# A factorised interaction network on one core: four embedding buffers for two, and one add moved from GpSimd to VectorE

## What was changed

The ring of embedding buffers grows from two to four, one for each tile, so GpSimd waits for no buffer. The add into VS leaves GpSimd's stream and is put behind VectorE's two adds into VO. VectorE's loop over pairs of tiles, which ran once, is written out.

```diff
-EMB_RING = 2
+EMB_RING = 4
...
             for t in range(TILES):
-                if t >= EMB_RING:
-                    pool.wait_ge(et_ready, 2 * (t - EMB_RING + 1))
                 for f in range(F):
                     pool.indirect_dma_start(
...
-                if t == 1:
-                    pool.wait_ge(squares_act, QTR // WPB)
-                    pool.wait_ge(corrX_loaded[0], 16 * LOADS_HALF)
-                    pool.wait_ge(corrO_loaded, 16 * 4 * LOADS_QUARTER)
-                    nc.gpsimd.tensor_tensor(VS[:, :, :], VS[:, :, :], corrS[:, :, :], ALU.add).then_inc(v_squares, 1)
...
                     correct_own(0)
                     correct_own(1)
+                    dve.wait_ge(squares_act, QTR // WPB)
+                    nc.vector.tensor_tensor(VS[:, :, :], VS[:, :, :], corrS[:, :, :], ALU.add).then_inc(v_squares, 1)
...
             tile(0, 0, 16 * QTR, True)
-            tile(1, 1, 16 * QTR, False)
-            with dve.Fori(1, TILES // EMB_RING) as i:
-                for slot in range(EMB_RING):
-                    tile(i * EMB_RING + slot, slot, (i + 1) * (16 * QTR), False)
+            for t in range(1, TILES):
+                tile(t, t, 16 * QTR, False)
```

## The program it belongs to

```python
e = jnp.stack([tbl_0[ids[:, 0]], ..., tbl_31[ids[:, 31]]], axis=1)       # 512 x 32 x 32
x = e
for W in (W0, W1):                       # W0: 1024 x 128, W1: 4096 x 128
    z = jnp.einsum('bhd,bmd->bhmd', e, x).reshape(b, 32 * prev, 32)
    x = jnp.einsum('bpd,pj->bjd', z, W)
    res.append(x)
z = jnp.sum(jnp.concatenate(res, axis=1), axis=-1)                        # 512 x 256
h = jnp.maximum(jnp.concatenate([z, dense_ctx], axis=1) @ W_top1 + b_top1, 0.0)
h = jnp.maximum(h @ W_top2 + b_top2, 0.0)
y = h @ W_top3
```

## Where the time went without the edit

| | before |
|---|---|
| device time, median of 3 (lowest, highest) | 286.55 us (283.86, 287.97) |
| span of the profiled execution (no other time of it was recorded) | 285.7 us |
| TensorE busy | 220.9 us, 77% |
| ScalarE busy | 170.3 us, 60% |
| GpSimd busy | 166.1 us, 58% |
| VectorE busy | 147.2 us, 52% |
| chain that ended last, by engine | GpSimd 43%, SyncE's queue 16%, issue 12%, TensorE 12%, DMA 8%, ScalarE 7%, VectorE 2% |
| GpSimd's gathers: 128, mean | 1.262 us, 161.5 us in all |
| DMA queue of the gathers | 4096 packets, 4.4% of 16 engines' span |

### Profiler output for the unedited kernel

How to read it: one execution, slowest core, us unless ns; L and a number is a source line. 1 busy time by engine, 2 the same in 40 slices (tenths; PEclk the granted TensorE clock), 3 DMA queues, 4 the chain that set the end, 5 groups by cost and what they waited for, 6 DMA issues and landing times.

```text
span 285.7 us, 5670 instructions
## 1 busy us (share of the span) xinstructions
PE 220.9 (77%) x2332; PEld 187.4 (66%) x2332; DVE 147.2 (52%) x217; ACT 170.3 (60%) x363; POOL 166.1 (58%) x133
## 2 busy tenths in 40 slices
PE   2999970894857372799949996894999399859996
PEld 2433410884847272798839995783999288749995
DVE  2872403579182326999914039992220789803001
ACT  2366662899943000399997129999630699977002
POOL 4777877788797306898777779887777000000000
PEclk9999995597886857599998999997799989969999
DMA  6999984655422530000000000000000000000000
GB/s 167 279 260 278 281 230 103 150 182 133 124 105 96 153 120 25 9 0 12 12 15 16 14 14 0 7 7 14 12 15 14 2 0 0 0 0 0 0 0 0
DMA packets 29857, 20.33 MB, mean 71 GB/s; under 512 B 4449, under 2 KB 28641, under 8 KB 29362
## 3 DMA queue, kind: packets, MB, share of 16 engines
q1 hardware_dynamic: 25746, 18.03, 22.2%
q0 software_dynamic: 4096, 2.11, 4.4%
HBM read 11.74 MB, written 8.39 MB: 70 GB/s over the span
## 4 chain that ended last, share of the span: by engine, by line
POOL 43%; SPq 16%; issue 12%; PE 12%; DMA 8%; ACT 7%; DVE 2%; POOLq 0%
POOL emb L340 42%; SPq L268 8%; DMA corrS<-cross_scratch_quarter 5%; PE pair L628 3%; PE acc L676 3%; SPq L296 2%; SPq L291 2%; ACT T L385 2%; SPq L280 2%; SPq L243 2%; DMA emb<-tbl_in,idx 2%; POOL VS L348 2%; ACT E L360 1%; PE acc L688 1%; ACT T L387 1%
## 5 line engine op out<-in xcount | busy, mean ns | idle before, releaser
L340 POOL DMA_INDIRECT emb<-tbl_in,idx x128 | 161.5, 1262 | 41.1 <-issue 38.5
L628 PE MATMUL pair<-E,z 128*128 128x128 f32 x512 | 75.8, 309 | 36.9 <-ACT T L388 19.4
L628 PEld LDWEIGHTS pair<-E,z 128*128 128x128 f32 x512 | 69.4, 218 | 41.7 <-issue 24.5
L360 ACT COPY E<-ET 32x256 f32<-32x256 f32 x60 | 40.2, 670 | 45.8 <-DVE ET L495 45.2
L385 ACT COPY T<-sg 64x128 f32<-64x128 f32 x128 | 49.1, 384 | 13.9 <-PE sg L639 8.2
L505 DVE TENSOR_TENSOR z<-ET 128x256 f32<-128x256 f32 x64 | 39.9, 670 | 0.2
L517 DVE COPY T<-pair 64x256 f32<-64x256 f32 x32 | 18.9, 591 | 39.8 <-PE sg L639 28.5
L676 PE MATMUL acc<-T,VX 128*128 128x128 f32 x256 | 33.2, 293 | 6.9 <-DVE VX L482 6.9
L676 PEld LDWEIGHTS acc<-T,VX 128*128 128x128 f32 x256 | 32.1, 208 | 7.7 <-DVE VX L482 7.1
L509 DVE TENSOR_TENSOR z<-ET 128x512 f32<-128x512 f32 x32 | 35.5, 1110 | 0.0
L494 DVE STREAM_TRANSPOSE ET<-emb 128x256 f32<-128x256 f32 x16 | 6.8, 427 | 46.1 <-DMA emb<-tbl_in,idx 46.0
(11 more groups left out here) (87 smaller groups left out, 196.8 us busy)
## 6 DMA issues: line engine op xcount, KB each, us to landing
cross_scratch<-T SPq DMA_DIRECT2D x8, 512.0 KB, 5.7
w<-L_rec_W_in SPq DMA_DIRECT2D x8, 256.0 KB, 5.5
emb<-tbl_in,idx POOLq DMA_INDIRECT x128, 2.7
cross_scratch<-T SPq DMA_DIRECT2D x8, 256.0 KB, 5.5
corrX<-cross_scratch SPq DMA_DIRECT2D x4, 512.0 KB
cross_scratch_quarter<-corrX SPq DMA_DIRECT2D x4, 256.0 KB, 3.5
cross_scratch_quarter<-corrX SPq DMA_DIRECT2D x8, 128.0 KB, 3.3
corrX<-cross_scratch SPq DMA_DIRECT2D x4, 256.0 KB
```

The costliest lines, as they stand in the source:

```text
L340: pool.indirect_dma_start(out=emb[:, t % EMB_RING, f * D:(f + 1) * D], out_offset=None, in_=tables[f][:, :], in_offset=bass.IndirectOffset ...
L360: nc.scalar.copy(view(E, ring * UB * Q * F + q * F, [[Q * F, UB], [QTR, 4], [1, QTR]], (lo, hi)), view(ET, u * UB, [[1, UB], [EXT * BB, 4] ...
L628: last = nc.tensor.matmul(pair_ps[s][c][0:PAIRS, b * Q * F:(b + 1) * Q * F], z[:, ring, bb, s * PAIRS:(s + 1) * PAIRS], E[:, ring, bb, :], ...
```

## Measured

The edit saved 3.2% of the run time.

| | before | changed |
|---|---|---|
| device time, median of 4 runs each (lowest, highest) | 286.03 us (283.86, 287.97) | 277.27 us (275.43, 278.15) |
| ratio, 95% interval | | 0.9675 [0.961, 0.9741] |
| span of the profiled execution | 285.7 us | 275.9 us |

The kernel is 3.3% faster. Measured once more on another occasion, the changed kernel took 275.02 us where the kernel before took 285.35 us: 0.9618 [0.9542, 0.9695].

What follows compares the result with a forecast made beforehand. The prediction had GpSimd lead the chain from 95 us, with only TensorE's idle gaps ahead of tiles 2 and 3 reaching the end. Terms: 7.5 + 1 + 1.5 - 1 = 9 us gained, giving 277.5 us, range 273 to 283.

Steps and rivals of the forecast that it cites:

- GpSimd lead the chain from 95 us on: Before the change: GpSimd waits 14.08 us for corrections, adds VS in 4.41 us, starts tile 2's gathers only at 114.29 us.
- The idle time ahead of tiles 2 and 3: TensorE's gaps of 2.59 and 4.90 us before those tiles' products vanish as gathers start about 19 us earlier: 7.5 us gained.
- What follows behind the gaps: ScalarE spreads the first two units before the contraction ends, so emptying starts sooner: at most 1 us gained.
- The set-up: VO adds without GpSimd's add beside them end 2.0 us sooner; with the VS add hidden, 1 to 2 us gained.
- the VS add hides behind the VO matmuls: In the set-up, the VS add on VectorE, estimated at 1.15 us, is covered by the VO matmuls.
- The gathers beside the last corrections: Some 14 more gathers travel beside the last corrections: 5.5 us per engine at worst, counted as 1 us lost.
- The rival of the forecast: Gathers double the 15 us of the last correction load, shifting everything to 292 us; chance of slower 0.04.

## Looking back

### Why the prediction came out right, and which of its terms did not

**The main cause.** GpSimd took its instructions in order. Before the change it stood still for 14.08 us until the last corrections had landed, then spent 4.41 us on one add, and began tile 2's gathers 0.15 us behind it. The first of them came 20.6 us later than in the changed kernel, the last of tile 3 17.9 us later. TensorE had finished the contraction of the tile before and idled 2.59 and 4.90 us until the next tile's products could be formed. With the wait out of GpSimd's stream, these idle times are gone. The runs show it from both sides. With the add on VectorE but the gathers held back until that add was done, the kernel took 286.59 us, as before (286.03 us); its gathers began 6.2 us after the corrections had landed, for 4.7 us before, so undisturbed adds on VectorE could still be worth up to about 1.5 us. With the add on GpSimd but behind the twelfth gather of tile 2, where the corrections have landed, it took 275.01 us, as the changed kernel in its second measurement (275.02 us). Not the add's engine, but what stood behind its wait, was the cost.

The forecast had GpSimd lead the chain from 95 us on. In the kernel before, the chain stands on the last correction load first, and GpSimd takes over with its add:

```profile
94.51 15.04 DMA corrS<-cross_scratch_quarter
...
109.72 4.41 POOL VS L348
```

No term of the forecast hung on that: what it priced were TensorE's gaps, not the 14 us.

**The idle time ahead of tiles 2 and 3: forecast 7.5 us, held.** Both gaps closed in full. That 9.29 and 9.32 us of VectorE's waits before are worth only 2.59 and 4.90 us was the right reading: the gap counts on the engine that has work ready and sets the end.

**What follows behind the gaps: forecast at most 1 us, measured 2.4 us.** From the end of tile 1's contraction the kernel took 114.0 us before and 104.1 us after, 9.9 us less, of which the gaps are 7.5 us. The rest was mis-sized. One part is the one the forecast named, ScalarE having spread the first two units ahead. In the kernel before, and then in the changed one, the second unit of tile 2 starts so:

```profile
180.62 2.05 PE L628 MATMUL pair<-E,z 128*128 128x128 f32 x16 [1.26 <-ACT T L388]
```

```profile
176.97 2.05 PE L621 MATMUL pair<-E,z 128*128 128x128 f32 x16 [0.31 <-ACT T L381]
```

The wait fell from 1.26 to 0.31 us, 0.95 us, because ScalarE began to empty the first unit 2.6 us after the start of tile 2's products (171.69 to 174.29 us) for 3.6 us before (174.32 to 177.96 us). The other part was not in the forecast: TensorE came back from its 4.90 us of idling at the lower clock. The first 16 products of tile 3 (stretch, its length, TensorE's busy time, granted clock, DMA share, GB/s), before:

```profile
228.19:231.58 3.39, 3.38 (x20) 0.58 0.00 0
```

and in the changed kernel, where they follow the contraction without a gap:

```profile
219.82:221.77 1.95, 1.95 (x22) 1.00 0.00 0
```

3.39 us at a granted clock of 0.58, mostly at 1.2 GHz, for 1.95 us at 1.00, which is 2.4 GHz: 1.44 us more. The gap of 4.90 us so cost 6.3 us; behind the gap of 2.59 us ahead of tile 2 the granted clock was 1.00. The Trainium skill ("TensorE: Matmul & The Clock Gate", section "Part 1: The HAM clock gate") tells of a clock that falls when TensorE idles and comes back only once it has been at work again; the two rows agree with that. The length of a gap alone does not settle the clock behind it: with four buffers and the add back between GpSimd's gathers, a gap of 2.84 us was followed by products at a granted clock of 0.57, and with the gathers held back until the add into VS was done, one of 3.22 us by products at 1.00.

**The set-up: forecast 1 to 2 us gained, measured none at the end of tile 1.** The adds into VO ran in 4.62 us for 6.64 us, as forecast. But the step "the VS add hides behind the VO matmuls" looked at TensorE alone. On VectorE the add of 1.23 us stands ahead of tile 1's transposes, so these began at 115.22 us for 116.31 us, only 1.1 us earlier, and ScalarE, which spreads from them, too. TensorE began tile 1 at 122.38 us for 124.40 us, and had finished its contraction at 171.85 us for 171.73 us. Of the lead of 2.0 us ScalarE took about 1.0 us back: TensorE waited 1.26 us for it ahead of the second unit, for 0.40 us before. The second unit before, and then changed:

```profile
129.76 2.05 PE L628 MATMUL pair<-E,z 128*128 128x128 f32 x16 [0.40 <-ACT T L388]
```

```profile
128.68 2.05 PE L621 MATMUL pair<-E,z 128*128 128x128 f32 x16 [1.26 <-ACT T L381]
```

The last unit took the other 1.0 us: after a wait for ScalarE of about 4.2 us in both kernels its first 16 products ran at the lower clock for longer, before and then changed:

```profile
148.14:151.05 2.91, 2.91 (x20) 0.67 0.10 17
```

```profile
147.12:150.90 3.78, 3.77 (x20) 0.50 0.10 13
```

The kernel before was the favoured one there: the two variants that kept a wait of over 14 us in GpSimd's stream (four buffers with GpSimd's add as before, and the gathers held back until VectorE's add) both show 3.8 us for these products in tile 1. With four buffers and GpSimd's add as before, the stretch from the VO adds to the end of tile 1's contraction took 63.2 us, for 62.0 to 62.5 us in four executions with VectorE's add and nothing holding the gathers. By that comparison the term is worth 0.7 to 1.2 us.

**The gathers beside the last corrections: forecast a loss of 1 us, none seen at the end.** 11 gathers, for the 14 of the forecast, began before the corrections had landed. The last correction load took 14.88 to 15.24 us in three executions without gathers beside it and 15.18 to 15.95 us in five with them, about 0.5 us more on average. When the corrections landed does not show it: between 106.7 and 109.6 us without the gathers, between 107.2 and 109.4 us with them. The rival of the forecast, a load twice as long and a time of 292 us, did not come near.

**The four buffers: no part of it.** With the add on VectorE and two buffers, GpSimd's wait for a free buffer was over before it was reached; the kernel took 275.83 us where the changed one took 275.02 us. With four buffers, VectorE's loop written out and the add put back between GpSimd's gathers, it took 285.73 us, the time before.

The forecast's terms added up to 277.5 us against 277.27 us measured, and that it is so close is luck. The gain of 9 us that it forecast was 8.8 us between the two medians, 9.8 us between the two profiled executions and 10.3 us on the second occasion. In the profiled executions the errors cancel: 1.4 us more behind the gaps and up to 1 us of contention that did not show, against 1.5 us of the set-up that was lost in tile 1.

### What to carry to other kernels

When an engine issues transfers in order, look for waits that belong to something else in its stream: the price is not the wait but whatever stands behind it, and it falls due much later, here 60 and 114 us after GpSimd went on (at 114.29 us), as gaps on TensorE. Moving the wait behind work that was due anyway was worth as much here as moving the operation to another engine. Size a gap on TensorE by the gap and by the clock of the matmuls behind it, and follow an operation that "hides" through every engine that it delays.

### What the runs showed of the hardware

Two adds met on VectorE and GpSimd, and the two took turns. Before the change the first VO add ran 2.29 us, GpSimd's add, begun 0.08 us after it, showed 4.41 us, and the second VO add 4.31 us:

```profile
109.64 2.29 DVE L488 TENSOR_TENSOR VO<-VO,corrO 128x2048 f32<-128x2048 f32 x1 [7.65 <-DMA corrS<-cross_scratch_quarter]
...
111.97 4.31 DVE L488 TENSOR_TENSOR VO<-VO,corrO 128x2048 f32<-128x2048 f32 x1
```

GpSimd's add ended at 114.13 us, 2.2 us after the end of the first VO add, and the second VO add 2.15 us after that. The Trainium skill ("SBUF — State Buffer", section "SBUF: two separate sides") calls the port pair that VectorE and GpSimd share an exclusive lock held for a whole instruction; these rows fit it.

The gathers can be held up beside VectorE as well. One that GpSimd starts among VectorE's products of two tensors can last until these pause:

```profile
117.67 9.60 POOL L338 DMA_INDIRECT emb<-tbl_in,idx  x1 [0.30 <-issue]
...
125.35 1.08 DVE L502 TENSOR_TENSOR z<-ET 128x512 f32<-128x512 f32 x1
...
161.73 6.12 POOL L338 DMA_INDIRECT emb<-tbl_in,idx  x1 [0.30 <-issue]
...
165.95 1.07 DVE L502 TENSOR_TENSOR z<-ET 128x512 f32<-128x512 f32 x1
```

In the changed kernel one took 6.12 us (161.73 to 167.85 us) while VectorE formed products without a gap from 158.38 to 167.02 us, and another 9.60 us (117.67 to 127.27 us) beside products from 117.59 to 126.43 us: each ended 0.83 or 0.84 us after the last product. A gather alone takes 0.94 us. No run varied VectorE's products to test what holds the gathers, and some gathers among them took only 1.2 us. Tile 2's gathers took 59.6 us and tile 3's 49.9 us, where 32 at 1.25 us from one to the next would take 40 us. As TensorE took 48.1 us from tile 2 to tile 3, GpSimd's gathers are no faster than the work that they feed: the last one of tile 3 was issued at 203.6 us, and VectorE began on that tile at 204.1 us. They are not yet TensorE's limit. In the kernel with the add behind the twelfth gather VectorE waited 3.70 us for the last gathers of tile 3, and TensorE's products still followed the contraction without a gap.
